# First edge stage of a four-layer graph network: radial matmuls set between the output matmuls, a ring of three banks, and the clearing of the sums issued on ScalarE's queue

## The chip, the cores and the metric

One core of a Trainium2 chip runs the whole kernel. The time is the device time of one execution in microseconds (us), the median of 3 runs.

## What is computed

Four graph layers run one after the other on 50000 nodes with 160 features (64 scalars, 32 vectors of three) and 25000 edges sorted by target node. The first layer is an attention layer:

```
x = _layernorm(x + _L0_gnn_ref(x, edge_attr_16, edge_attr_4, ...), axis=-1)
...
s_n, v_n = _equiv_layernorm(s, v, gamma_s, beta_s, gamma_v)
msg_s = (s_n @ Ws_src)[src] + (s_n @ Ws_dst)[dst]
msg_v = jnp.einsum('ncx,cd->ndx', v_n, Wv_src)[src] + jnp.einsum('ncx,cd->ndx', v_n, Wv_dst)[dst]
w1 = rbf @ W_rbf
m1_s, m1_v = _cg_tp(msg_s, msg_v, y0, y1, w1[:, :CS], ...)
a = (m1_s @ W_alpha).reshape(e, H, AS_)
...
alpha = ex / (den[dst] + 1e-16)
...
agg = jax.ops.segment_sum(alpha * h, dst, num_segments=n)
```

For every edge the two nodes' rows are normalised and mixed into a message; the message is multiplied with the edge's four spherical components and with 224 radial weights (`rbf @ W_rbf`, 16 inputs); two sets of matmuls follow, a softmax over the edges of a node, and a sum into the node's row. The other three layers are of the same build without the attention.

## The kernel before

The kernel is written as one stream of instructions for each engine, with counted semaphores between them. Eight stages run in the order E0, N0, E1, N1, E2, N2, E3, N3: an edge stage and a node stage for each layer. An edge stage makes 50 trips of 4 x 125 edges, a node stage 98 trips of 4 x 128 nodes. The change touches E0 and the start of the program.

**One trip of E0.** POOL (GpSimd) gathers 8 blocks of 125 rows from x by the lists in `gidx` (L790), two trips ahead. DVE takes mean and variance of the scalars (`norm_stats`, tile `bst`, L1576 and L1580) and adds up squares (L1582) that ACT made of the vectors (`squares`, tile `sqv`, L958 and L959). POOL raises the variances to the power -0.5 (`inv_norms`, L829 and L830), DVE scales the rows (`norm_rows`, tile `XN`, L1592 and L1597). PE transposes XN in three chunks n0 to n2, multiplies them with the message weights `wm` (L1197 to L1199), and ACT copies the message out of PSUM (`MG`, L968). DVE multiplies it with the edge's components (`inputs`, L1474 to L1504: first `yc`, then tile `EE`). PE transposes EE. The radial weights of the trip come from PE too: `es_in` is transposed (`e`), and `radial_out` makes three chunks w0, w1, w2 with `fc2` (L1227), which ACT copies into `WT`. DVE multiplies transposed EE and WT (`products`, L1533). PE's `outputs` (L1253 to L1257) make two halves o0 and o1 in PSUM, which ACT copies into `O` (L1026). DVE's `first_outputs` (from L1608, tile `LK`) make the logits and the inputs E of the second matmuls; PE transposes those (t0 to t2) and, in the next trip, runs `second_outputs` (L1278 to L1280), which ACT copies (L1014). DVE's `attention` (L1641 to L1662) weights and sums up, and POOL scatters the rows into `agg` (L820).

**What sets the order.** Nothing but the order of each engine's stream and the waits in it. Chunks that PE leaves for ACT go through a ring `psR` of PSUM banks: `RING_E` (L108) gives the steps of a trip (10 in E0), `ring_step` (L238) the place of each chunk, and `ring_banks` the number of banks: 3 where the steps divide by three, otherwise 2. PE waits before it writes a bank that ACT has not emptied. In the kernel before, PE's order in a trip is e, second outputs, o0, o1, n0 to n2, messages, w0 to w2, t0 to t2, transposes of EE; ACT's copies follow it, and the squares for the trip after next stand last.

**Start of the program.** SP issues the load of `dst_i`, then `hrow_i` (one element to each of 125 x 125 places), three small `edge_i` loads, then the 89 loads of the weights (L634), a store of `runs` and `scatter_ids`, which DVE made from the target list, and after that store has landed (L639) the lists and inputs of trips 0 and 1 (L651 to L667). Then it waits for the weights and issues the clearing of `agg` (L675 to L678), and behind it the lists of trip 2:

```
sp.wait_ge(w_load, N_LOAD)
...
for i in range(24):
    sp.dma_start(az[i], zeros[:, :, :].broadcast_to((128, 4, 784))).then_inc(z_store, 16)
```

PE, ACT and DVE first work on the weights (PE L1143 on `wval`, DVE L1444 to L1449) when all of them have landed; only then do they come to the first trip. The first scatter waits for the clearing (`z_store`, L817).

Of the kernel before, what the change touches and what calls it, by code (L numbers as in the profile page):

```python
# [26 lines left out]
EP = 125  # L27
# [80 lines left out]
RING_E = {0: 10, 1: 6, 2: 6, 3: 9}  # L108
# [129 lines left out]
def ring_step(l, tr, what):  # L238

    k, n = int(what[1:] or 0), CHUNKS[l]
    if l == 0:
        lead = 7
        if what[0] == "t":
            return 0, lead + (0 if tr.g == ETRIPS - 1 else 7) + k
        if tr.g == 0:
            return None, {"n": 0, "e": 3, "w": 4}[what[0]] + k
# [12 lines left out]
    return -2, lead + 2 * n + k  # L262
# [21 lines left out]
def ring_inc(l, what):  # L284

    return 2 if l == 3 and what == "h" else 1
# [24 lines left out]
def gnn_kernel(nc, A, out):  # L311
# [4 lines left out]
    with ctx:  # L316
# [22 lines left out]
        zeros = sb("zeros", [128, 1, 784])  # L339
# [100 lines left out]
        AG = [sb(f"AG{q}", [NP, T, AW]) for q in range(NBUF)]  # L440
# [161 lines left out]
        N_CLEAR = len(cleared)  # L602
        N_LOAD = 16 * len(loads)
# [13 lines left out]
        def _(sp):  # L617

            sp.dma_start(dst_i[:, :], A["dst"].rearrange("(p t) -> p t", t=ET)).then_inc(g_load, 16)
            sp.dma_start(hrow_i[:, :], A["dst"].rearrange("(a p t) -> t a p", a=1, t=ET)[0]  # L620
                         .broadcast_to((EP, EP)), allow_slow_non_contiguous=True).then_inc(g_load, 16)

# [13 lines left out]
            sp.wait_ge(w_dve, GRAPH_STEPS)  # L636
            sp.dma_start(runs_d[:, :, :], runs[:, :, :]).then_inc(g_store, 16)
            sp.dma_start(scix_d[:, :], scix[:, :]).then_inc(g_store, 16)
            sp.wait_ge(g_store, 32)  # L639

            for l in range(4):
# [22 lines left out]
                def load_attrs(tr):  # L664
                    q = tr.q
                    sp.dma_start(y_in[q][:, :, :], y_v[tr.lin(1, 0)]).then_inc(S4["ldy"][q], 16)
                    sp.dma_start(kc[q][:, :, :], k_v[tr.lin(1, 0)]).then_inc(S4["ldy"][q], 16)  # L667

                for g in range(2):
# [95 lines left out]
        def _(gp):  # L765
# [3 lines left out]
            gp.memset(zeros[:, :, :], 0.0).then_inc(w_zero, 1)  # L769
# [12 lines left out]
            for l in range(4):  # L782
# [26 lines left out]
                def scatters(tr):  # L809
                    b = tr.b  # L810
                    wait(gp, S2["scid"][b], cnt2(ph, "scid", tr))
                    gp.sem_inc(go, 1)
                    wait(gp, S["msg_done"], cnt(ph, "msg_done", tr))
                    gp.sem_inc(go, 1)
                    if tr.g == 0 and l == 0:

                        gp.wait_ge(z_store, 16 * 24)  # L817
# [114 lines left out]
        def _(ac):  # L932

            ac.wait_ge(w_zero, N_CLEAR + 1)
# [8 lines left out]
            for l in range(4):  # L943
# [18 lines left out]
                def norm_and_messages(tr):  # L962
# [3 lines left out]
                    evac(tr, "n2", ET_[2][:, :], 2 * CS, EC, ACT.Identity, scale=gs[:, 0:1], bias=bs[:, 0:1])  # L966
                    ac.wait_ge(S["ob_full"], ob_val(ph, tr, "M"))
                    ac.copy(MG[:, :, :].rearrange("p (b t) f -> p b (t f)", b=2), psO[0:EP, :, 0:2 * F])\  # L968
                      .then_inc(S["ob_evac"], 1)
# [8 lines left out]
                def radial_out(tr):  # L978
# [3 lines left out]
                    for c in range(nc_):  # L982
                        w = 96 if c == 2 else 128
                        evac(tr, f"w{c}", wT[tr.b][c][0:w, 0:EC], w, EC)
# [14 lines left out]
                if l == 0:  # L999
                    squares(Trip(0, 0))  # L1000
                    norm_and_messages(Trip(0, 0))
                    radial_in(Trip(0, 0))
                    radial_out(Trip(0, 0))
                    squares(Trip(0, 1))
# [13 lines left out]
                def first_trip(tr):  # L1018
# [3 lines left out]
                    if tr.has(-1, ETRIPS):  # L1022
                        second_outputs(tr.shift(-1))
                    for h in range(2):
                        ac.wait_ge(S["ob_full"], ob_val(ph, tr, f"o{h}"))
# [12 lines left out]
                    if tr.has(2, ETRIPS):  # L1038
                        squares(tr.shift(2))
# [101 lines left out]
        def _(pe):  # L1141
# [13 lines left out]
            for l in range(4):  # L1155
# [28 lines left out]
                def norm_and_messages(tr):  # L1184

                    pe.wait_ge(S["xn_done"], cnt(ph, "xn_done", tr))
                    for c in range(3):
# [4 lines left out]
                        last.then_inc(S["pe_ring"], 1)  # L1192
                    out_of_ring(tr, "n2")
# [8 lines left out]
                def radial_in(tr):  # L1202
# [6 lines left out]
                    last.then_inc(S["pe_ring"], 1)  # L1209
# [9 lines left out]
                def radial_out(tr):  # L1219

                    out_of_ring(tr, "h" if l else "e")
                    pe.sem_inc(pe_go, 1)
                    src = hidT[:, :] if l else esT[0:rad, :]
                    for c in range(nc_):
                        w = 96 if c == 2 else 128
                        bank = slot(tr, f"w{c}")
                        pe.matmul(bank[0:w, 0:EC], fc2[l][:, 128 * c:128 * c + w], src, start=True, stop=True)\  # L1227
                          .then_inc(S["pe_ring"], 1)

                def inputs_t(tr, E_, what):  # L1230

                    for c in range(nc_):
# [4 lines left out]
                        last.then_inc(S["f_done" if what is None else "pe_ring"], 1)  # L1237

                def outputs(tr):

                    pe.wait_ge(S["prod_done"], cnt(ph, "prod_done", tr, nc_))
                    w = EOW[l]
                    per_bank = 1 if l == 0 else 2
                    for j in range(T):
                        if j % (2 * per_bank) == 0:
                            if l == 0:
                                ob_free(ob_val(ph, tr, f"o{j // 2}"))
# [14 lines left out]
                if l == 0:  # L1262
                    norm_and_messages(Trip(0, 0))
# [19 lines left out]
                def first_trip(tr):  # L1283
# [5 lines left out]
                    if tr.has(-1, ETRIPS):  # L1289
                        second_outputs(tr.shift(-1))  # L1290
                    outputs(tr)
# [646 lines left out]
```

## Time and profile before

| | us |
|---|---|
| median of 3 runs (lowest, highest) | 5534.59 (5534.29, 5542.61) |
| the profiled execution: its own time | 5528.55 |
| its span, first to last instruction | 5526.8 |
| busy in the span: PE / DVE / POOL / ACT | 4073.6 / 3974.2 / 3492.9 / 2295.1 |
| E0: first products of trip 0, 1 and 49 | 126.53, 202.26, 1584.85 |
| from 202 to 1585 us: DVE / PE / POOL / ACT busy | 1185.66 / 1156.96 / 986.88 / 488.82 |
| from 202 to 1585 us: TensorE's granted clock | 0.79 |

A trip of E0 is read from one group of products (DVE L1533) to the next. A row of the timeline gives start, duration, engine, line, operation with output and inputs, and in brackets how long the engine stood idle before it and what it then waited for. SPq is SP's queue of DMA issues: the duration there is the time that the issue took on SP, not the transfer.

### The profile page before, as it was taken

To read this page: it belongs to the slowest core of one execution; us is meant where nothing else is said; L and a number is where in the kernel's file an instruction comes from. 1 tells how busy PE (TensorE), PEld (TensorE's weight loads), DVE (VectorE), ACT (ScalarE), POOL (GpSimd) and SP (SyncE) were. 2 spreads that over 40 slices of the span, in tenths; PEclk is the share of its full clock that TensorE was granted. 3 is DMA by queue.
4 is the path that set the end of the run, shared out by engine and by line. 5 is a ranking of instruction groups with operands and counts; after the bars stand their busy time and mean duration, and the time that the engine had idled before them with its cause. 6 is when DMAs were issued, how large, how long until landed. Compare 5 with 4: busy or idle time off the path is not lost.

```text
span 5526.8 us, 96494 instructions
## 1 busy us (share of the span) xinstructions
PE 4073.6 (74%) x19471; PEld 3025.4 (55%) x19471; DVE 3974.2 (72%) x14143; ACT 2295.1 (42%) x4753; POOL 3492.9 (63%) x4409
## 2 busy tenths in 40 slices
PE   1588888888866668777666667877666699997887
PEld 1466666666645554454455545544466455555665
DVE  2588888888869994444588865545688766665998
ACT  0233333333325553333244443333355544443777
POOL 2477777777734447888644458888556678785444
PEclk9787787778778787888766668888776699998999
DMA  5411111111118872222356542222477522223776
GB/s 172 154 35 35 37 35 35 35 36 36 35 40 227 235 217 56 53 53 53 87 178 182 174 131 53 55 54 55 144 210 213 167 58 62 61 62 101 235 235 206
DMA packets 760876, 594.36 MB, mean 108 GB/s; under 512 B 307759, under 2 KB 643135, under 8 KB 760720
## 3 DMA queue, kind: packets, MB, share of 16 engines
q1 hardware_dynamic: 603152, 449.29, 28.2%
q0 software_dynamic: 157568, 143.55, 11.0%
q14 instruction: 126, 1.03, 0.1%
q8 instruction: 30, 0.49, 0.0%
HBM read 361.87 MB, written 245.17 MB: 110 GB/s over the span
## 4 chain that ended last, share of the span: by engine, by line
DVE 34%; PE 20%; issue 17%; POOL 13%; DMA 7%; ACT 4%; SPq 3%; DVEq 1%; POOLq 1%; ACTq 0%
POOL agg L820 6%; PE ps L1143 5%; DVE nbs L1876 5%; PE ps L1227 3%; DVE AGN L1823 3%; DMA agg<-OUT,scid 3%; PE ps L1253 3%; DVE R L1852 3%; PE ps L1315 2%; POOL G L790 2%; DVE nmv L1883 2%; DMA es_in<-in_edge_attr 2%; DVE R L1864 2%; PE ps L1257 2%; SPq L678 2%
## 5 line engine op out<-in xcount | busy, mean ns | idle before, releaser
L820 POOL DMA_INDIRECT agg<-OUT,scid x800 | 1039.6, 1300 | 322.9 <-issue 254.2
L1533 DVE TENSOR_TENSOR PR<-ps,WT 128x500 f32<-128x500 f32 (+1 forms) x500 | 329.7, 676 | 709.3 <-PE ps L1315 688.9
L1372 PE MATMUL ps<-nwm,WT 128*128 128x128 f32 (+1 forms) x3136 | 590.8, 346 | 186.2 <-DVE R L1852 185.5
L1372 PEld LDWEIGHTS ps<-nwm,WT 128*128 128x128 f32 x3136 | 524.4, 243 | 277.9 <-DVE R L1852 233.0
L1253 PE MATMUL ps<-rb,PR 128*125 128x193 f32 (+2 forms) x1600 | 543.2, 427 | 96.4 <-ACT O L1014 43.0
L790 POOL DMA_INDIRECT G<-tab_a,gidx x400 | 519.6, 1299 | 135.8 <-issue 125.8
L790 POOL DMA_INDIRECT Y<-in_x,gidx x300 | 415.5, 1385 | 208.4 <-issue 208.4
L874 POOL TENSOR_TENSOR nrs<-nrs,mhalf 128x4 f32<-128x4 f32 x392 | 411.5, 1050 | 71.9 <-POOL nrs L873 71.9
L1143 PE MATMUL ps<-ident,es_in 125*16 125x125 f32 (+2 forms) x800 | 153.5, 328 | 346.5 <-DMA es_in<-in_edge_attr 341.8
L1876 DVE BATCH_NORM_STATS2 nbs<-R 128x6 f32<-128x160 f32 x1568 | 394.0, 314 | 13.5
L950 ACT ACTIVATE WT<-ps 128x500 f32<-128x500 f32 (+1 forms) x500 | 293.3, 587 | 251.8 <-PE ps L1227 251.8
L1143 PE MATMUL ps<-ident,X 128*128 128x128 f32 x1176 | 246.5, 349 | 192.0 <-ACT XR L1090 185.6
L1070 ACT ACTIVATE Y<-R,nrs 128x160 f32<-128x160 f32 x800 | 351.0, 515 | 78.7 <-POOL nrs L876 78.1
L1081 ACT COPY WT<-ps 128x640 f32<-128x640 f32 x392 | 270.2, 689 | 262.7 <-PE ps L1143 262.3
L1257 PE MATMUL ps<-ra,PR 128*125 128x97 f32 (+2 forms) x1600 | 377.1, 323 | 0.0
L1253 PEld LDWEIGHTS ps<-rb,PR 128*125 128x125 f32 x1600 | 302.6, 232 | 136.1 <-ACT O L1014 52.2
L1227 PE MATMUL ps<-hidT,fc 64*128 64x500 f32 (+1 forms) x700 | 342.4, 616 | 2.5 <-ACT hidT L950 2.5
L1143 PEld LDWEIGHTS ps<-ident,es_in 125*16 125x16 f32 (+2 forms) x800 | 75.4, 107 | 481.9 <-issue 465.3
L1315 PE MATMUL ps<-ET,wf 128*128 128x500 f32 (+1 forms) x700 | 332.4, 604 | 0.0
L873 POOL TENSOR_SCALAR nrs<-nmv 128x4 f32<-128x4 f32 x392 | 91.0, 232 | 381.7 <-DVE nmv L1883 363.2
L1257 PEld LDWEIGHTS ps<-ra,PR 128*125 128x125 f32 x1600 | 327.9, 229 | 0.0
L950 ACT ACTIVATE ET<-ps 128x500 f32<-128x500 f32 (+1 forms) x500 | 277.0, 584 | 108.8 <-PE ps L1143 108.7
(255 smaller groups left out, 10100.2 us busy)
## 6 DMA issues: line engine op xcount, KB each, us to landing
X<-tab_a SPq DMA_DIRECT2D x196, 322.0 KB, 3.7
agg<-zeros SPq DMA_DIRECT2D x24, 1568.0 KB, 19.1
AG<-agg SPq DMA_DIRECT2D x98, 384.0 KB, 3.1
tab_a<-Y SPq DMA_DIRECT2D x100, 322.0 KB, 4.3
AG<-agg SPq DMA_DIRECT2D x98, 328.0 KB, 4.5
AG<-agg SPq DMA_DIRECT2D x98, 324.0 KB, 3.8
AG<-agg SPq DMA_DIRECT2D x98, 322.0 KB, 3.5
X<-tab_b SPq DMA_DIRECT2D x98, 322.0 KB, 4.2
```

The source lines that it names most:

```text
L790: return gp.indirect_dma_start(dst[:, j, :], None, TABLE[l][:, :], bass.IndirectOffsetOnAxis(ap=ids[:, j:j + 1], axis=0))
L820: gp.indirect_dma_start(agg[:, :], bass.IndirectOffsetOnAxis(ap=scid[b][:, j:j + 1], axis=0), OUT[b][:, j, :], None, bounds_check=AROWS - ...
L874: c.step(gp.tensor_tensor(nrs[y][:, :, 0], nrs[y][:, :, 0], mhalf[:, 0:T], ALU.pow))
L950: ac.activation(dst, psR[0:rows, pos % R_, 0:cols], func, **kw)\
L1070: last = ac.activation(Y[tr.m][:, j, 0:F], R[y][:, j, 0:F], ACT.Identity, bias=nrs[y][:, j, 1:2], scale=nrs[y][:, j, 0:1])
L1143: return pe.transpose(dst, src, ident[0:parts, 0:parts])
L1227: pe.matmul(bank[0:w, 0:EC], fc2[l][:, 128 * c:128 * c + w], src, start=True, stop=True)\
L1253: pe.matmul(dst[:, o:o + w], PR[0][:, at], rb[l][:, :], start=True, stop=True)
L1257: last = pe.matmul(dst[:, o + 96:o + w], PR[1][:, at], ra[l][:, :], start=False, stop=True, skip_group_check=True)
L1315: pe.matmul(psF[0:w, c, 0:EC], wf[0:w, 0:w], ET_[c][0:w, :], start=True, stop=True)\
L1372: pe.matmul(NPO[b][:, j // 2, o + 32:o + w], NT[b][:, j * NP:(j + 1) * NP], nwm[l][:, :], start=l < 3, stop=True, skip_group_check=l == 3)
L1876: ins = ve.bn_stats(nbs[:, j, :], r[:, j, 0:F])
```

## The change

Two things change, the trip of E0 and the start.

In the trip, `radial_out` is taken apart. PE makes chunk w0 of the next trip ahead of o0, w1 ahead of o1, and w2 between the three transposes of XN and the messages. ACT copies in the same order, and its squares for the trip after next move from the trip's end to a place ahead of the message's copy. The ring has 12 steps (e and t0 count two), and with that three banks. The statistics on POOL and DVE stay where they were. In the prologue the squares of trip 1 come right behind those of trip 0.

At the start, `hrow_i` and the clearing are issued on ACT's queue. The source of zeros is no longer a tile of 784 columns but the whole of the buffers `AG` (now one tile of 4608 columns, cleared by POOL), and there are 17 transfers in rows of 18432 bytes where there were 24 in rows of 3136 bytes. The clearing no longer waits for the weights. On SP the lists and inputs of trips 0 and 1 come ahead of the weights, and only the loads of `runs` for these trips stay behind the store.

```diff
-RING_E = {0: 10, 1: 6, 2: 6, 3: 9}
+RING_E = {0: 12, 1: 6, 2: 6, 3: 9}
...
-        lead = 7
+        lead = 8
...
-        return -1, lead + {"e": 0, "n": 1, "w": 4}[what[0]] + k
+        return -1, lead + {"e": 1, "w0": 2, "w1": 3, "n0": 4, "n1": 5, "n2": 6, "w2": 7}[what]
...
-    return 2 if l == 3 and what == "h" else 1
+    return 2 if (l, what) in ((3, "h"), (0, "e"), (0, "t0")) else 1
...
-        AG = [sb(f"AG{q}", [NP, T, AW]) for q in range(NBUF)]
+        AGall = sb("AG", [NP, NBUF * T * AW])
...
-            sp.dma_start(hrow_i[:, :], A["dst"].rearrange("(a p t) -> t a p", a=1, t=ET)[0]
-                         .broadcast_to((EP, EP)), allow_slow_non_contiguous=True).then_inc(g_load, 16)
...
-            sp.wait_ge(w_zero, 1 + N_CLEAR)
-            for dst, src in loads:
-                sp.dma_start(dst, src, allow_slow_non_contiguous=True).then_inc(w_load, 16)
...
                 for g in range(2):
                     load_idx(Trip(0, g))
                     load_radial(Trip(0, g))
-                    load_attrs(Trip(0, g))
+                    load_y(Trip(0, g))
                 if l == 0:
-                    sp.wait_ge(w_load, N_LOAD)
-                    az = agg.rearrange("(p i) f -> p (i f)", p=128).rearrange("p (i k f) -> i p k f", k=4, f=784)
-                    for i in range(24):
-                        sp.dma_start(az[i], zeros[:, :, :].broadcast_to((128, 4, 784))).then_inc(z_store, 16)
+                    sp.wait_ge(w_zero, 1 + N_CLEAR)
+                    for dst, src in loads:
+                        sp.dma_start(dst, src, allow_slow_non_contiguous=True).then_inc(w_load, 16)
+                    sp.wait_ge(w_dve, GRAPH_STEPS)
+                    sp.dma_start(runs_d[:, :, :], runs[:, :, :]).then_inc(g_store, 16)
+                    sp.dma_start(scix_d[:, :], scix[:, :]).then_inc(g_store, 16)
+                    sp.wait_ge(g_store, 32)
+                for g in range(2):
+                    load_runs(Trip(0, g))
...
+            ac.dma_start(hrow_i[:, :], A["dst"].rearrange("(a p t) -> t a p", a=1, t=ET)[0]
+                         .broadcast_to((EP, EP)), allow_slow_non_contiguous=True).then_inc(g_load, 16)
+            ac.wait_ge(w_zero, N_CLEAR + 2)
+            az = agg.rearrange("(p i) f -> p (i f)", p=128)
+            for i in range(Z_DMAS):
+                lo, hi = i * Z_PER * AW, min((i + 1) * Z_PER, Z_ROWS) * AW
+                ac.dma_start(az[:, lo:hi], AGall[:, 0:hi - lo]).then_inc(z_store, 16)
...
                     for h in range(2):
+                        if tr.has(1, ETRIPS):
+                            radial_chunk(tr.shift(1), h)
                         ac.wait_ge(S["ob_full"], ob_val(ph, tr, f"o{h}"))
...
                     if tr.has(1, ETRIPS):
-                        norm_and_messages(tr.shift(1))
-                        radial_out(tr.shift(1))
+                        norm_t(tr.shift(1))
+                        radial_chunk(tr.shift(1), 2)
+                    if tr.has(2, ETRIPS):
+                        squares(tr.shift(2))
+                    if tr.has(1, ETRIPS):
+                        messages_out(tr.shift(1))
...
                     inputs_t(tr)
-                    if tr.has(2, ETRIPS):
-                        squares(tr.shift(2))
...
+                                if tr.has(1, ETRIPS):
+                                    radial_chunk(tr.shift(1), j // 2)
+                                if j == 0 and tr.has(1, ETRIPS):
+                                    pe.wait_ge(S["prod_done"], cnt(ph, "prod_done", tr, nc_))
                                 ob_free(ob_val(ph, tr, f"o{j // 2}"))
...
                     if tr.has(1, ETRIPS):
-                        norm_and_messages(tr.shift(1))
-                        radial_out(tr.shift(1))
+                        norm_t(tr.shift(1))
+                        radial_chunk(tr.shift(1), 2)
+                        messages_in(tr.shift(1))
```

ACT in a steady trip, before (from the copies of o0 and o1 to the trip's end; `WT` are the radial chunks, `sqv` the squares, `MG` the message):

```order
L1026 COPY O<-ps 125x576 x2
L1029 ACTIVATE SG<-O 125x384
L950 ACTIVATE ET<-ps,gamma_v 96x500 x2
L950 ACTIVATE ET<-ps,beta_s,gamma_s 128x500
L968 COPY MG<-ps 125x640
L950 ACTIVATE WT<-ps 128x500 x2
L950 ACTIVATE WT<-ps 96x500
L1036 ACTIVATE pc<-dd 125x32
L950 ACTIVATE ET<-ps 128x500 x2
L950 ACTIVATE ET<-ps 96x500
L958 ACTIVATE sqv<-Y 125x384
L959 ACTIVATE sqv<-GD 125x384
```

The same piece of ACT's stream now:

```order
L960 ACTIVATE WT<-ps 128x500
L1046 COPY O<-ps 125x576
L960 ACTIVATE WT<-ps 128x500
L1046 COPY O<-ps 125x576
L1049 ACTIVATE SG<-O 125x384
L960 ACTIVATE ET<-ps,gamma_v 96x500 x2
L960 ACTIVATE ET<-ps,beta_s,gamma_s 128x500
L960 ACTIVATE WT<-ps 96x500
L968 ACTIVATE sqv<-Y 125x384
L969 ACTIVATE sqv<-GD 125x384
L980 COPY MG<-ps 125x640
L1060 ACTIVATE pc<-dd 125x32
```

The radial copies have moved ahead of o0, o1 and the message, and the two squares stand ahead of the message's copy instead of behind the last transposes.

PE in a steady trip now, from the last matmul of o1 to the first of the messages (`fc_0` are the radial weights, `wm` the message weights):

```order
L1292 MATMUL ps<-ra,PR 125x192
L1165 MATMUL ps<-ident,XN 96x125 x8
L1165 MATMUL ps<-ident,XN 128x125 x4
L1254 MATMUL ps<-esT,fc_0 96x500
L1221 MATMUL ps<-wm_vs,ET 125x96
L1222 MATMUL ps<-wm_vd,ET 125x96
L1223 MATMUL ps<-wm_s,ET 125x64
```

Here w2 stands ahead of the messages; before, all three radial matmuls followed the messages.

ACT's first rows now, at the program's start:

```order
L937 DMA hrow_i<-in_dst 125x125x1
L943 DMA agg<-AG 128x4608 x16
L943 DMA agg<-AG 128x1536
L946 ACT_TABLE_LOAD
L946 COPY wvt<-ps 64x96
L947 COPY wvt<-ps 64x32
```

Before, ACT's stream began with the table load; the DMAs ahead of it are new on this engine.

## Rows read from the trace of the kernel before

**Rows 1.** DVE's waits, 202 to 1585 us: us in total, times, longest us.

```profile
DVE XN L1592 <- POOL lrs L830: 76.0, 48, 1.8
DVE lst L1582 <- ACT sqv L959: 24.9, 14, 2.9
...
DVE LK L1608 <- ACT O L1026: 8.0, 13, 0.8
```

**Rows 2.** Timeline of DVE, one steady trip.

```profile
865.40 1.84 DVE L1533 TENSOR_TENSOR PR<-ps,WT 128x500 f32<-128x500 f32 x3 [0.23 <-DVE lst L1582]
868.80 0.98 DVE L1592 TENSOR_SCALAR XN<-Y,lst,lrs 125x64 f32<-125x64 f32 x4 [1.56 <-POOL lrs L830]
...
886.38 0.17 DVE L1474 COPY yc<-y_in 125x16 f32<-125x16 f32 x1
...
893.17 1.85 DVE L1533 TENSOR_TENSOR PR<-ps,WT 128x500 f32<-128x500 f32 x3 [0.21 <-PE ps L1143]
```

**Rows 3.** Timeline of PE in that trip.

```profile
869.67 0.75 PE L1253 MATMUL ps<-rb,PR 128*125 128x288 f32 x2 [0.89 <-ACT O L1014]
...
872.72 0.75 PE L1253 MATMUL ps<-rb,PR 128*125 128x288 f32 x2 [0.73 <-ACT O L1026]
...
878.53 0.45 PE L1197 MATMUL ps<-wm_vs,ET 96*125 96x96 f32 x2 [0.93 <-ACT ET L950]
...
881.29 3.05 PE L1227 MATMUL ps<-esT,fc 16*128 16x500 f32 x6
```

**Rows 4.** Timeline of POOL, the last gather of that trip.

```profile
881.64 1.21 POOL L790 DMA_INDIRECT Y<-in_x,gidx  x1 [0.30 <-issue]
```

**Rows 5.** Timelines round the products of trip 1 and trip 49.

```profile
195.91 1.22 POOL L790 DMA_INDIRECT Y<-in_x,gidx  x1 [0.30 <-issue]
...
199.50 0.53 ACT L958 ACTIVATE sqv<-Y 125x384 f32<-125x384 f32 x1 [46.60 <-DMA Y<-in_x,gidx]
...
200.34 0.56 ACT L950 ACTIVATE esT<-ps 16x500 f32<-16x500 f32 x1
...
202.26 1.84 DVE L1533 TENSOR_TENSOR PR<-ps,WT 128x500 f32<-128x500 f32 x3
...
1584.85 0.68 DVE L1533 TENSOR_TENSOR PR<-ps,WT 128x500 f32<-128x500 f32 x1 [1.19 <-PE ps L1143]
```

**Rows 6.** SP's queue and POOL at the start.

```profile
1.53 19.64 SPq L625 DMA_DIRECT2D edge_i<-in_dst  x1
...
77.60 90.14 SPq L678 DMA_DIRECT2D agg<-zeros  x24
...
6.88 0.75 POOL L769 MEMSET zeros<- 128x784 f32 x1
```

**Rows 7.** Timelines of PE and DVE, weights' landing to trip 0's products.

```profile
69.10 0.34 PE L1143 MATMUL ps<-ident,wval 96*64 96x96 f32 x1 [69.10 <-DMA nwr<-in_L_gnn_Wpv]
...
96.08 1.11 DVE L1576 BATCH_NORM_STATS2 bst<-Y 125x6 f32<-125x64 f32 x8 [21.96 <-DMA Y<-in_x,gidx]
...
104.70 1.87 DVE L1592 TENSOR_SCALAR XN<-Y,lst,lrs 125x64 f32<-125x64 f32 x8 [5.76 <-POOL lrs L830]
...
117.75 0.18 DVE L1474 COPY yc<-y_in 125x16 f32<-125x16 f32 x1 [10.03 <-ACT MG L968]
...
125.55 0.95 DVE L1582 TENSOR_REDUCE lst<-sqv 125x8 f32<-125x768 f32 x1 [2.04 <-ACT sqv L959]
```

**Rows 8.** Timeline of PE between trip 0 and trip 1.

```profile
184.44 0.99 PE L1143 MATMUL ps<-ident,es_in 125*16 125x125 f32 x4 [30.23 <-DMA es_in<-in_edge_attr]
```

**Rows 9.** DMA (packets, MB, share; us to landing): 104-150, 84-104, 38-69 us.

```profile
q1 hardware_dynamic: 6000, 18.24, 101.7%
...
q1 hardware_dynamic: 1987, 6.04, 85.8%
...
Y<-in_x,gidx POOLq DMA_INDIRECT x8, 8.0
...
DMA packets 3406, 0.20 MB, mean 6 GB/s; under 512 B 3391, under 2 KB 3391, under 8 KB 3405
```

More of the change, by code:

```diff
@@ L439, in gnn_kernel @@
         X = [sb(f"X{q}", [NP, T, XW]) for q in range(NBUF)]
-        AG = [sb(f"AG{q}", [NP, T, AW]) for q in range(NBUF)]
+        AGall = sb("AG", [NP, NBUF * T * AW])
+        AG = [AGall[:, q * T * AW:(q + 1) * T * AW].rearrange("p (t f) -> p t f", t=T) for q in range(NBUF)]
         XA = [sb(f"XA{q}", [NP, T]) for q in range(NBUF)]
@@ L602, in gnn_kernel @@
         N_CLEAR = len(cleared)
+        Z_ROWS, Z_PER = AROWS // 128, NBUF * T
+        Z_DMAS = -(-Z_ROWS // Z_PER)
         N_LOAD = 16 * len(loads)
@@ L768, in _ @@
                 gp.memset(t[:, :], 0.0).then_inc(w_zero, 1)
-            gp.memset(zeros[:, :, :], 0.0).then_inc(w_zero, 1)
+            gp.memset(AGall[:, :], 0.0).then_inc(w_zero, 1)
             gp.memset(ident[:, :], 0.0).then_inc(w_zero, 1)
@@ L1000, in _ @@
                     squares(Trip(0, 0))
-                    norm_and_messages(Trip(0, 0))
+                    squares(Trip(0, 1))
+                    norm_t(Trip(0, 0))
+                    messages_out(Trip(0, 0))
                     radial_in(Trip(0, 0))
                     radial_out(Trip(0, 0))
-                    squares(Trip(0, 1))
                 else:
@@ L1023, in first_trip @@
                         second_outputs(tr.shift(-1))
+                    if tr.has(-1, ETRIPS) and tr.has(1, ETRIPS):
+                        wait(ac, S["prod_done"], cnt(ph, "prod_done", tr.shift(-1), nc_))
                     for h in range(2):
+                        if tr.has(1, ETRIPS):
+                            radial_chunk(tr.shift(1), h)
                         ac.wait_ge(S["ob_full"], ob_val(ph, tr, f"o{h}"))
@@ L1208, in radial_in @@
                         last = tr_(bank[0:rad, j * EP:(j + 1) * EP], es_in[b][:, j * rad:(j + 1) * rad], EP)
-                    last.then_inc(S["pe_ring"], 1)
+                    last.then_inc(S["pe_ring"], ring_inc(l, "e"))
                 def radial_hidden(tr):
@@ L1222, in radial_out, with radial_chunk @@
                     pe.sem_inc(pe_go, 1)
+                    for c in range(nc_):
+                        radial_chunk(tr, c)
+                def radial_chunk(tr, c):
                     src = hidT[:, :] if l else esT[0:rad, :]
[L1224 to L1228, printed above, removed]
+                    w = 96 if c == 2 else 128
+                    bank = slot(tr, f"w{c}")
+                    pe.matmul(bank[0:w, 0:EC], fc2[l][:, 128 * c:128 * c + w], src, start=True, stop=True)\
+                      .then_inc(S["pe_ring"], 1)
                 def inputs_t(tr, E_, what):
@@ L1236, in inputs_t @@
                             last = tr_(bank[0:w, j * EP:(j + 1) * EP], E_[:, j, 128 * c:128 * c + w], EP)
-                        last.then_inc(S["f_done" if what is None else "pe_ring"], 1)
+                        if what is None:
+                            last.then_inc(S["f_done"], 1)
+                        else:
+                            last.then_inc(S["pe_ring"], ring_inc(l, f"t{c}"))
                 def outputs(tr):
-                    pe.wait_ge(S["prod_done"], cnt(ph, "prod_done", tr, nc_))
                     w = EOW[l]
                     per_bank = 1 if l == 0 else 2
+                    if l or tr.g == ETRIPS - 1:
+                        pe.wait_ge(S["prod_done"], cnt(ph, "prod_done", tr, nc_))
                     for j in range(T):
@@ L1262, in _ @@
                 if l == 0:
[L1263 removed]
+                    norm_t(Trip(0, 0))
+                    messages_in(Trip(0, 0))
                 radial_in(Trip(0, 0))
@@ L1290, in first_trip @@
                         second_outputs(tr.shift(-1))
+                    if tr.has(1, ETRIPS):
+                        out_of_ring(tr.shift(1), "e")
+                        pe.sem_inc(pe_go, 1)
                     outputs(tr)
                     if tr.has(1, ETRIPS):
-                        norm_and_messages(tr.shift(1))
-                        radial_out(tr.shift(1))
+                        norm_t(tr.shift(1))
+                        radial_chunk(tr.shift(1), 2)
+                        messages_in(tr.shift(1))
                     pe.wait_ge(S["e2_done"], cnt(ph, "e2_done", tr))
```

31 lines of the change are left out of this document (18 added, 13 removed).

## The prediction, made before the change was run

> **What bounds the kernel now.** I read the busy times by stretch first (in the table above): from 202 to 1585 us DVE is the busiest engine, 1185.66 of 1383 us or 86%, so a trip of E0 is bounded by DVE and by what DVE waits for. The list of DVE's waits shows three that matter [rows 1]: in every trip 1.6 us for POOL's power (76.0 us in 48 trips), in 14 trips for ACT's squares (24.9 us), in 13 trips for ACT's copy of the outputs (8.0 us). Then I read one trip without the last two [rows 2]: from products to products 893.17 - 865.40 = 27.77 us. Over all, trips 1 to 49 take 1584.85 - 202.26 = 1382.6 us [rows 5], 28.80 each. The start was read last: products of trip 0 begin at 126.5 us [rows 7], of trip 1 only at 202.26 [rows 5], 76 us later, because the inputs of trip 2 stand behind the clearing in SP's queue and PE waits 30.23 us for them [rows 8]. PE's row at 69.10 shows the wait for the weights, DVE's at 96.08 and ACT's at 199.50 the waits for gathers whose lists were loaded late [rows 5, 7]. The time is measured to about 0.2%, or 11 us; less than that is no change.
>
> **The trip: what is removed.** Squares no longer stand behind the last transposes, so DVE's 24.9 us for them go. PE's three radial matmuls, 3.05 us for six passes, so 1.02 us a chunk [rows 3], move into gaps in which PE now waits for ACT: w0 into 0.89 us, w1 into 0.73, w2 into 0.93 [rows 3]. I cost w0 and w2 at nothing, covered by these gaps; w1 overhangs by 0.3 us, and o1 comes that much later. Without the cover the price of each is the whole 1.02 us, and it lands on the output copy. A third bank lets PE run on; nothing in the waits shows PE held by the ring, so I give it nothing.
>
> **The trip: what is added.** On ACT the message's copy now stands behind the squares, and those wait for gathers. POOL starts the trip's last gather 881.64 - 865.40 = 16.24 us behind the products [rows 2, 4]. From such a start to the squares it is 199.50 - 195.91 = 3.59 us, and the two squares take 200.34 - 199.50 = 0.84 [rows 5]. The copy of the message and its signal cost about 0.7 us (an estimate: one copy of 640 columns beside 0.5 for a square of 384 [rows 5]). So the message is there 21.4 us behind the products, where DVE takes it up at 886.38 - 865.40 = 20.98 [rows 2]: a new wait of 0.4 us in every trip. Trips with a late output copy have no such wait, but their old one (8.0 / 13 = 0.6 us on average, 0.8 at most [rows 1]) grows by w1's 0.3 to 0.9 or 1.1. Together: 48 trips times 0.45 to 0.8 are 22 to 38 us, less the 24.9 + 8.0 of before, gives -11 to +5.5. I take **-3**. The 1.6 us for the power stay, since statistics keep their order.
>
> **The start: what moves.** Call T the time at which all weights have landed. Before, T is 69.10 [rows 7]. From T the chain is: weights worked on until 96.08 - 21.96 = 74.12, 5.0 us; statistics from 96.08 to 104.70 - 5.76 = 98.94, 2.9 us; power 3.6 us (in a steady trip, 868.80 less 865.40 - 0.23 [rows 2]); rows, transposes and message from 104.70 to 117.75, 13.05 us; from there to the products 125.55 + 0.95 - 117.75 = 8.75 us, less the 2.04 us for the squares of trip 1, which come first now [rows 7]. That is T + 31.2 for trip 0, and with one trip of 28.2 us **T + 59.4** for trip 1. Gathers of trips 0 and 1 and the lists of trip 2 no longer stand in this chain: their loads are ahead of the weights or off the clearing's queue. The break-even is T = 202.26 - 59.4 = 142.9.
>
> **Where T falls.** SP loses the 19.64 us for which it stood behind the `hrow_i` load [rows 6]; ACT takes that over and can start clearing at about 22 us. POOL's longer memset (4608 columns where 784 took 0.75 us [rows 6], 4.4 us by the same rate) is done by then and costs nothing. SP's loads start at about 7 us, when POOL has cleared their tiles (its row at 6.88 [rows 6]). Between 21.2 and 69.1 us 89 loads went out and landed [rows 6, 7], 0.54 us each, so 28 of them are out when clearing starts and 61 remain. Clearing is 24 x 128 x 4 x 784 x 4 bytes = 38.5 MB; alone it ran at 18.24 MB in 46 us = 397 GB/s [rows 9], so 97 us, to about 119. The price of a small load beside it no row shows directly. The nearest row: gathers beside the clearing kept pace with their issue, but landed 8.0 us after it instead of 3.6 [rows 5, 9], 4.4 us late. One engine of 16 moves an old piece of 3136 bytes in 0.126 us, so that is some 35 pieces; a new piece of 18432 bytes takes 0.743 us, and 35 of them 26 us. Lower bound: loads keep pace, T = 7 + 48 + 2 + 4.4 = 61. Upper bound: every small packet waits for one piece (3406 packets, 213 for each engine, in the last 31 us [rows 9], against 136 pieces in all), and T is the clearing's end, about 125. I take what lies between: each remaining load has one turn against one piece, 61 x 0.743 = 45 us, and the last has the lag in pieces: T = 22 + 45 + 26 + 1 = **94**. ACT now issues the clearing and could be held by it: SP's issues took 90.14 us [rows 6], so ACT would be free for its first copies at 112 at the latest, which acts like T = 112.
>
> The DMA issues of ACT and SP stay on one set of engines. The Trainium skill, page "DMA: Bandwidth & Descriptors", section "Queues, rings and completion order", says that each engine goes round its queues and drains a whole packet of several descriptors from one before it turns to the next. By that rule, with several pieces of clearing in a turn, the weights would be done only with the clearing, and the sum would give the 5514 of the second rival and not 5483; the gathers that kept pace beside the clearing [rows 9] speak against turns that long.
>
> **The sum.** Start: 94 + 59.4 - 202.3 = -49; trips -3; together -52. The profiled execution (5528.55) would come to 5477. It lies 6 us under the median 5534.59, which I carry along: **5483**, and between T = 83 and 115 with the trips' bounds some 5466 to 5510.
>
> **Rivals.**
> 1. *The loads keep pace with their issue.* T = 61, or 83 with the lag in pieces; the start gives -82 to -60, the time is 5450 to 5472. For it: gathers did keep pace [rows 9]. Against: pieces are six times as long.
> 2. *Packet against piece.* T = 125: -18 - 3 = -21, 5514. For it: the count of small packets above. In this case the change hardly does what it says: the clearing only moves from ahead of trip 2 to ahead of the weights.
> 3. *The output copy becomes the wait of every trip.* The granted clock averages 0.79 over these trips (table), so TensorE is at the lower of its two levels (1.2 and 2.4 GHz) for part of the time. PE stands idle longer at a trip's end once the radial matmuls are gone from there; if the lower level then covers the outputs of each trip, DVE waits 1.1 us for O in all 48 trips: 53 - 33 = +20 instead of -3, 5506. The 13 waits for O [rows 1] speak for it, the many trips without one against.
> 4. *Slower: the clearing takes longer beside the loads and holds the weights to its end.* Its place is T; it decides from T = 142.9, a rate of 329 GB/s. Beside gathers the clearing ran at 6.04 MB in 20 us = 302 GB/s [rows 9]: 22 + 127 + 4 = 153, so +11 at the start, and with the trips' upper bound of +5.5 the time is 5550. Against it: small loads carry few bytes.
>
> **How the numbers follow.** Forecast 0.33, rivals 0.20, 0.20, 0.08 and 0.19. Faster by over 0.2% means under 5523.5: forecast and rival 1 wholly, most of 2 (0.12 of 0.20) and of 3 (0.07), 0.72. Within 0.2%: the rest of 2 and 3 and the milder part of 4, 0.13. Slower: 0.15. The range reaches from rival 1's lower end, 5450, to 5546, which leaves out the worse half of rival 4 and what falls below rival 1.
>
> **What would show it.** In the profile after: PE's first matmul on the weights at 94 us (61 to 125 for rivals 1 and 2, over 143 for 4); products of trip 1 59 us behind it, without a wait for `es_in`; no DVE waits for squares; a new wait of DVE for the message's copy, about 0.4 us and nearly each trip; waits for the output copy of 0.9 us, in 13 trips (48 for rival 3). From trip 1 to 49 1372 to 1388 us. The prediction is wrong if T is outside 83 to 115, if trips shrink by over 0.3 us because gathers land ahead of the squares' place, or if a wait that I have not named takes the place of the squares'.

## The result and the profile after

The changed kernel takes 5521.07 us (median of 8 runs, 5517.29 to 5528.27) against 5538.93 for the kernel before in the same runs (5534.29 to 5547.66): 0.9968 of it, 95% interval 0.9957 to 0.9979, or 12 to 24 us less. The forecast was 52 us less, so the direction held and the size did not. The time lies near the second rival (T = 125, 5514).

The start, first. SP's queue of DMA issues in the changed kernel: start, time of the issue, line.

```profile
22.47 0.47 SPq L674 DMA_DIRECT2D wm_s<-in_L_gnn_Ws_dst  x1
...
45.30 1.45 SPq L674 DMA_DIRECT2D r2b<-in_L_gnn_Wv_vlin  x1
...
68.85 3.44 SPq L674 DMA_DIRECT2D r2b<-in_L_gnn_Wv_vlin  x1
...
107.10 7.52 SPq L674 DMA_DIRECT2D nwr<-in_L_gnn_Wpv  x4
```

Most loads of a weight went out in 0.4 to 0.6 us before the clearing flowed, then in 1.2 to 1.7, later in up to 3.6. The last four took 7.52 us and were issued at 114.6. ACT issued the clearing:

```profile
10.83 64.25 ACTq L943 DMA_DIRECT2D agg<-AG  x17
```

Its queue let go of ACT at 75.08 us, long before the weights landed, so ACT's own issues held nothing up. PE's first matmul on the weights, where the row of before [rows 7] had 69.10:

```profile
127.48 0.34 PE L1165 MATMUL ps<-ident,wval 96*64 96x96 f32 x1 [127.48 <-DMA nwr<-in_L_gnn_Wpv]
```

T is **127.48** and not 94. DVE's timeline goes on from there:

```profile
159.41 1.46 DVE L1573 TENSOR_TENSOR PR<-ps,WT 128x500 f32<-128x500 f32 x2 [0.90 <-PE ps L1165]
...
173.97 0.42 DVE L1648 SCALAR_TENSOR_TENSOR LK<-O 125x256 f32<-125x256 f32 x1 [8.78 <-ACT O L1046]
...
189.26 1.84 DVE L1573 TENSOR_TENSOR PR<-ps,WT 128x500 f32<-128x500 f32 x3
...
1575.88 0.68 DVE L1573 TENSOR_TENSOR PR<-ps,WT 128x500 f32<-128x500 f32 x1 [1.19 <-PE ps L1165]
```

Products of trip 0 begin 31.9 us behind T, those of trip 1 29.85 us later, with 8.78 us of waiting for the output copy in trip 0 (3.45 in the trace of before). Trip 1 begins at 189.26 instead of 202.26, so the start gave 13.0 us. The wait of PE for `es_in` [rows 8] is gone. Trips 1 to 49 take 1575.88 - 189.26 = 1386.6 us instead of 1382.6.

What DVE waits for in those trips (us in all, times, longest):

```profile
DVE XN L1632 <- POOL lrs L833: 76.0, 48, 1.8
DVE LK L1648 <- ACT O L1046: 27.1, 38, 1.1
...
DVE yc L1514 <- ACT MG L980: 11.7, 30, 0.5
```

Of the rows of before [rows 1] the power stays, the squares are gone, the output copy went from 8.0 to 27.1, and the message's copy is new. One trip shows how. ACT:

```profile
926.22 0.58 ACT L960 ACTIVATE WT<-ps 96x500 f32<-96x500 f32 x1
931.87 0.53 ACT L968 ACTIVATE sqv<-Y 125x384 f32<-125x384 f32 x1 [5.07 <-DMA Y<-in_x,gidx]
...
932.72 0.67 ACT L980 COPY MG<-ps 125x640 f32<-125x640 f32 x1
```

PE in the same trip:

```profile
918.72 0.65 PE L1288 MATMUL ps<-rb,PR 128*125 128x288 f32 x2
...
920.87 0.75 PE L1288 MATMUL ps<-rb,PR 128*125 128x288 f32 x2
...
928.81 0.35 PE L1223 MATMUL ps<-wm_s,ET 128*125 128x64 f32 x2
933.17 2.94 PE L1165 MATMUL ps<-ident,E 125*128 125x125 f32 x12 [4.01 <-DVE E L1544]
```

DVE in the same trip:

```profile
912.07 1.84 DVE L1573 TENSOR_TENSOR PR<-ps,WT 128x500 f32<-128x500 f32 x3 [0.21 <-PE ps L1165]
...
923.91 0.42 DVE L1648 SCALAR_TENSOR_TENSOR LK<-O 125x256 f32<-125x256 f32 x1 [0.19 <-ACT O L1046]
...
933.42 0.18 DVE L1514 COPY yc<-y_in 125x16 f32<-125x16 f32 x1 [0.40 <-ACT MG L980]
...
940.23 1.85 DVE L1573 TENSOR_TENSOR PR<-ps,WT 128x500 f32<-128x500 f32 x3 [0.21 <-PE ps L1165]
```

PE's last message matmul ends at 929.2, 17 us behind the products at 912.07. ACT copies the message only at 932.72, because the squares ahead of it wait 5.07 us for gathers, and DVE takes it up 0.40 us late at 933.42. The output copy comes late too: LK waits 0.19 here, 0.71 on average over its 38 waits. PE stands idle for 4.01 us behind the messages, where before it still had radial matmuls to make.

### The profile page after: what moved, and what is told of

Read it like the earlier page. It is cut to its first block, busy times and chain, and to the rows that moved or that the text cites. A ratio compares the mean times of both kernels' runs of the same rounds, so it can differ in the third digit from the quotient of the medians.

```text
span 5521.1 us, 96619 instructions
## 1 busy us (share of the span) xinstructions
PE 4053.4 (73%) x19471; PEld 3044.4 (55%) x19471; DVE 3976.0 (72%) x14143; ACT 2290.0 (41%) x4753; POOL 3464.6 (63%) x4409
## 3 DMA queue, kind: packets, MB, share of 16 engines
q1 hardware_dynamic: 574850, 410.69, 26.5%
## 4 chain that ended last, share of the span: by engine, by line
DVE 31%; issue 23%; POOL 15%; PE 14%; DMA 9%; ACT 3%; SPq 3%; DVEq 1%; POOLq 1%; ACTq 0%
POOL agg L823 6%; DVE nbs L1916 5%; DMA agg<-OUT,scid 3%; PE ps L1165 3%; DVE AGN L1863 3%; POOL G L793 3%; DVE R L1892 3%; POOL Y L793 3%; PE ps L1288 2%; DVE nmv L1923 2%; PE ps L1355 2%; DMA es_in<-in_edge_attr 2%; SPq L674 2%; PE ps L1254 2%; DVE R L1904 2%
## 5 line engine op out<-in xcount | busy, mean ns | idle before, releaser
L823 POOL DMA_INDIRECT agg<-OUT,scid x800 | 1018.2, 1273 | 326.9 <-issue 251.6
L1165 PE MATMUL ps<-ident,E 125*128 125x125 f32 (+1 forms) x1300 | 240.7, 340 | 161.3 <-DVE E L1544 155.1
L960 ACT ACTIVATE esT<-ps 16x500 f32<-16x500 f32 (+2 forms) x200 | 115.6, 578 | 522.2 <-PE ps L1165 522.1
```

Of the source, the lines that this page charges most:

```text
L960: ac.activation(dst, psR[0:rows, pos % R_, 0:cols], func, **kw)\
L1165: return pe.transpose(dst, src, ident[0:parts, 0:parts])
```

## The experiments

All kernels compute the whole reference. The table has them beside the two kernels; T is the time of PE's first matmul on the weights, "trip 1" the start of its products, the ratio is to the kernel before.

| kernel | T | trip 1 | trips 1 to 49 | ratio (95% interval) |
|---|---|---|---|---|
| before | 69.10 | 202.26 | 1382.6 | 1 |
| changed | 127.48 | 189.26 | 1386.6 | 0.9968 (0.9957, 0.9979) |
| start_only | 126.33 | 183.78 | 1389.6 | 0.9973 (0.9964, 0.9982) |
| trips_only | 69.15 | 207.70 | 1384.7 | 1.0018 (1.0009, 1.0027) |
| small_pieces | 99.46 | 181.66 | 1381.8 | 0.9958 (0.9946, 0.9970) |
| pool_clear | 102.18 | 174.70 | 1386.2 | 0.9951 (0.9936, 0.9965) |
| message_first | 125.33 | 187.11 | 1358.1 | 0.9918 (0.9905, 0.9931) |
| squares_only | 125.41 | 183.65 | 1368.5 | 0.9969 (0.9943, 0.9995) |
| w1_later | 125.90 | 188.68 | 1349.7 | 0.9921 (0.9908, 0.9933) |
| late_clear | 54.28 | 157.28 | 1359.9 | 0.9872 (0.9858, 0.9886) |
| message_again | 125.66 | 183.62 | 1359.4 | 0.9918 (0.9905, 0.9932) |
| late_clear_w1 | 54.43 | 157.44 | 1349.0 | 0.9850 (0.9837, 0.9864) |
| before_again | 69.14 | 202.48 | 1384.7 | 1.000 (0.999, 1.001) |
| after_again | 125.53 | 186.67 | 1386.9 | 0.9972 (0.9960, 0.9983) |

**1. The two halves apart.** `start_only` keeps the trips of before and takes the hunks of the diff from the tile `AGall` to ACT's first DMAs; `trips_only` takes the rest.

```diff
start_only, against the changed kernel (the trips' code goes back with it):
-RING_E = {0: 12, 1: 6, 2: 6, 3: 9}
+RING_E = {0: 10, 1: 6, 2: 6, 3: 9}
trips_only, against the changed kernel (the start's order goes back with it):
-                ac.dma_start(az[:, lo:hi], AGall[:, 0:hi - lo]).then_inc(z_store, 16)
+                        sp.dma_start(az[i], zeros[:, :, :].broadcast_to((128, 4, 784))).then_inc(z_store, 16)
```

> The start of the changed kernel with the trips of the kernel before. Theory A (the gain comes from the start alone, the trips lose a little): weights land at 127 us, products of trip 1 at 189 to 191 us, trips 1 to 49 take 1382.6 us as before, the time is 13 to 18 us under the kernel before and up to 4 us under the changed kernel. Theory B (the trips gain too, and the one profiled execution hides it): 5 to 8 us under the kernel before only, and over the changed kernel.

> The trips of the changed kernel with the start of the kernel before. Theory A: products of trip 1 at 200 to 202 us, trips 1 to 49 take 1386 to 1388 us (waits for the output copy some 27 us and for the message's copy some 12 us in place of 25 us for squares and 8 for the output copy), the time is 0 to 5 us over the kernel before. Theory B: 5 to 12 us under it.

The start alone gives 10 to 20 us, as theory A had it; the trips alone cost 5 to 15. In the start-only profile the waits for squares are larger than in the profile of before:

```profile
DVE lst L1592 <- ACT sqv L969: 32.8, 17, 3.0
...
DVE LK L1618 <- ACT O L1036: 8.1, 13, 0.8
```

So DVE waited 32.8 us for squares here and 24.9 there with the same code of the trips. Two profiles of one kernel differ in these trips by 0.3 to 2.1 us (the repeats in the table), so the 7 us between 1382.6 and 1389.6 are more than that, and no run tells whether the new start has a part in them. `trips_only` has the trips' new waits without the new start: 24.8 us for the output copy and 14.2 for the message, none for squares. It also loses 5.4 us at trip 1, beyond theory A's bound. ACT's rows at that place:

```profile
199.53 0.53 ACT L958 ACTIVATE sqv<-Y 125x384 f32<-125x384 f32 x1 [56.94 <-DMA Y<-in_x,gidx]
...
200.38 0.67 ACT L970 COPY MG<-ps 125x640 f32<-125x640 f32 x1
```

The message of trip 1 waits behind the squares of trip 2, and with the old start their gathers land only at 199.5, behind the clearing. The new order of ACT thus costs more with the old start, and the halves do not add up: -15 and +10 against -18 together. The 5.4 us are part of this gap of 13; the rest is no more than the three intervals leave open.

**2. Why the weights land late.** Two edits change the clearing alone. A piece is one row of it, which a DMA engine moves as one packet. `small_pieces` clears in the old rows of 3136 bytes, still on ACT's queue; `pool_clear` lets POOL issue the large ones behind its first gathers.

```diff
small_pieces:
-                ac.dma_start(az[:, lo:hi], AGall[:, 0:hi - lo]).then_inc(z_store, 16)
+                ac.dma_start(az[i], AGall[:, 0:784]...broadcast_to((128, 4, 784))).then_inc(z_store, 16)
pool_clear:
-                ac.dma_start(az[:, lo:hi], AGall[:, 0:hi - lo]).then_inc(z_store, 16)
+                        gp.dma_start(az[:, lo:hi], AGall[:, 0:hi - lo]).then_inc(z_store, 16)
```

> The changed kernel, but the clearing on ACT's queue in the pieces of before: 24 transfers in rows of 3136 bytes. Theory A (each DMA engine takes one packet of the weights for one piece of the clearing, so the piece's size sets when the weights land): a small packet waits 0.13 us instead of 0.74, the weights land at 58 to 70 us. ACT is then held by its own issues until 100 to 112 us (SP's issues of the same pieces took 90 us), so the first work on the weights starts only there, products of trip 1 at 160 to 172 us, and the time is 17 to 29 us under the changed kernel. Theory B (a second issuing engine slows SP's issues from 0.5 to 1.3 us each, whatever the piece): the issues still last to 100 us and more, the weights land at 105 us or later, products of trip 1 not before 164 us.

> The changed kernel, with the clearing issued by POOL behind the gathers of trips 0 and 1, from about 38 us, in the same pieces of 18432 bytes. Theory A (pieces in flight delay each small packet by about one piece): SP's loads slow from 0.5 to over 1 us each from 38 us on though ACT issues nothing, weights land at 95 to 125 us. Theory B (two issuers of ACT and SP share something in issuing, and POOL's does not): the loads keep 0.5 us each, weights land at 55 to 65 us, products of trip 1 at 114 to 124 us.

The packets of the queues from 60 to 80 us (packets, MB, share of 16 engines), first in the changed kernel, where q10 is ACT's clearing and q1 are SP's loads:

```profile
q10 hardware_dynamic: 514, 8.53, 99.7%
q1 hardware_dynamic: 514, 0.02, 1.5%
```

514 against 514; 8.53 MB are 463 pieces of 18432 bytes, and the other 51 packets of q10 carry 4 bytes each. Where POOL issues the clearing, it is q0:

```profile
q0 software_dynamic: 522, 8.52, 99.6%
q1 hardware_dynamic: 522, 0.01, 1.5%
```

522 against 522. With small pieces:

```profile
q10 hardware_dynamic: 2620, 7.97, 101.3%
q1 hardware_dynamic: 858, 0.02, 2.5%
```

Here it is three pieces for one packet. Equal counts alone would also fit turns of several packets on either side. But the trace has the start and length of every packet, and put in order engine by engine (worked out from where one packet ends and the next starts) they alternate: from 60 to 80 us 490 of 502 turns of the loads in the changed kernel are single packets, and 501 of 511 in `pool_clear`. So with pieces of 18432 bytes the engines take one small packet for one piece, whichever engine issued the piece, and the loads are held to the clearing's pace: 514 packets in 20 us, or 25.7 in a us. In `pool_clear`, around the start of the clearing at 38.58 us and at the last loads, SP's queue reads

```profile
39.39 0.41 SPq L674 DMA_DIRECT2D r2b<-in_L_gnn_Wv_vlin  x1
39.85 1.52 SPq L674 DMA_DIRECT2D r2x<-in_L_gnn_Wv_vlin  x1
...
69.26 5.15 SPq L674 DMA_DIRECT2D nwr<-in_L_gnn_Wpv  x4
```

with ACT issuing nothing. All loads were issued at 74.41 us, and the last landed at 102.18: these 28 us belong to the turns and not to the issue. With small pieces the turns no longer bound the loads, and T falls by 28 us, but to 99 and not to the 58 to 70 of theory A. The last load is issued at 94.27 us there, 5 us ahead of T:

```profile
89.16 5.11 SPq L674 DMA_DIRECT2D nwr<-in_L_gnn_Wpv  x4
```

So what bounds it is SP's issue, 1.2 us for a load as theory B had it, though not for B's reason: in `pool_clear` POOL had issued its last piece at 47.62 us, no second engine issued clearing behind that, and SP's loads still took 1.2 us. A load's issue slows from 0.41 to 1.2 us and more as soon as clearing flows, whoever issued it. Both theories had one half of it. In `small_pieces` the time hardly gained, because ACT was held by its issues, as theory A had it:

```profile
10.83 107.24 ACTq L942 DMA_DIRECT2D agg<-AG  x24
```

PE's rows there, weights landed at 99.46, and then 20.02 us of waiting for ACT:

```profile
99.46 0.34 PE L1165 MATMUL ps<-ident,wval 96*64 96x96 f32 x1 [99.46 <-DMA nwr<-in_L_gnn_Wpv]
119.82 0.42 PE L1172 MATMUL ps<-wg,wvt 64*64 64x32 f32 x2 [20.02 <-ACT wvt L947]
```

**3. Clearing behind the weights.** `late_clear`, on top of `message_first` below, starts the clearing when the weights have landed.

```diff
             ac.copy(rb[0][0:32, 224:256], psR[0:32, 2, 0:32]).then_inc(w_act, 1)
+            ac.wait_ge(w_zero, N_CLEAR + 2)
+            clear(0, 7)
...
+                    clear(7, 11)
...
+                    clear(11, 14)
...
+                        clear(14, Z_DMAS)
```

> The message-first kernel, with the clearing started only when the weights have landed, and issued by ACT in four portions of 7, 4, 3 and 3 transfers that its queue can hold. Theory A (the clearing's pieces in flight slow SP's loads): loads alone go out at 0.5 us each, weights land at 54 to 58 us instead of 125, products of trip 1 at 112 to 120 us. The first scatter then waits for the clearing until 155 to 165 us and holds POOL, which gives back some 20 to 30 us. In all 40 to 55 us under the message-first kernel. Theory B (SP's loads are slow by themselves once ACT's hrow load or the gathers run beside them): weights not before 75 us, the time less than 30 us under.

T is 54.28, in theory A's bounds: the loads are slow only beside the clearing. The gain is 25 us by the ratios and not 40 to 55, since the lists of trip 2 now meet the clearing:

```profile
83.08 17.67 SPq L641 DMA_DIRECT2D gidx<-in_src  x1
100.79 16.65 SPq L643 DMA_DIRECT2D gidx<-in_dst  x1
```

Each of these issues took some 17 us. From 100 to 120 us the counts are 163 packets of the loads to 523 of the clearing, but by the same ordering the loads' packets lie on five of the 16 engines and alternate one to one there. POOL's first gather of trip 2 came 36 us late:

```profile
128.89 1.34 POOL L793 DMA_INDIRECT Y<-in_x,gidx  x1 [36.11 <-issue]
```

Trip 1 begins at 157.28 instead of 112 to 120. The price did not go away; it moved from the weights to the next small loads.

**4. What the trips lost.** `message_first` swaps two calls on ACT, `w1_later` on top of it moves w1 behind o1, and `squares_only` leaves the trips of before as they were, but for the place of the squares.

```diff
message_first:
-                    if tr.has(2, ETRIPS):
-                        squares(tr.shift(2))
                     if tr.has(1, ETRIPS):
                         messages_out(tr.shift(1))
+                    if tr.has(2, ETRIPS):
+                        squares(tr.shift(2))
w1_later (PE; ACT alike):
-                                if tr.has(1, ETRIPS):
-                                    radial_chunk(tr.shift(1), j // 2)
+                                if j == 0 and tr.has(1, ETRIPS):
+                                    radial_chunk(tr.shift(1), 0)
...
+                        radial_chunk(tr.shift(1), 1)
                         norm_t(tr.shift(1))
squares_only (on start_only):
                         radial_out(tr.shift(1))
+                    if tr.has(2, ETRIPS):
+                        squares(tr.shift(2))
```

> The changed kernel with ACT's message copy ahead of the squares, not behind them. Theory A (the message is ready 16.8 us behind the products and its copy waits only for squares whose gathers land at 19.8): DVE's 11.7 us of waits for the message go, the squares are still in time, nothing takes their place; trips 1 to 49 take 1373 to 1377 us, the time is 9 to 13 us under the changed kernel. Theory B (the wait only covers another, the late output copy or the squares): trips 1 to 49 stay at 1384 to 1388 us, the time within 3 us of the changed kernel.

> The message-first kernel with radial chunk w1 behind o1 instead of ahead of it, on PE and ACT. Theory A (w1 overhangs its gap and makes the output copy late): DVE's waits for the output copy fall from 17 us to 5 to 10 us, the message is still in time, trips 1 to 49 take 1345 to 1352 us instead of 1358, the time is 6 to 13 us under the message-first kernel. Theory B (the copy is late because TensorE runs at its lower level at the trip's start): the waits stay at 14 to 20 us, the time within 4 us of the message-first kernel.

> The new start with the trips of before, two banks and all radial matmuls behind the messages; only ACT's squares move, from the trip's end to behind the radial copies. Theory A (the place of the squares was the fault of the trips before, and the radial split brings nothing): the 33 us of waits for squares go, waits for the output copy stay at 8 us, trips 1 to 49 take 1352 to 1360 us, the time is within 6 us of the message-first kernel. Theory B (the split is needed to give ACT and PE the time): waits for the squares or for the transposes stay at 15 us or more, trips 1 to 49 take over 1368 us, the time is over 10 us above the message-first kernel.

> The message-first kernel once more, as the base for the next one. Theory A (its gain is real and does not hang on one execution): trips 1 to 49 take 1355 to 1362 us, the time is 28 to 40 us under the changed kernel, 0.9905 to 0.9931 of the kernel before. Theory B (the first profile caught a favourable execution): trips 1 to 49 over 1370 us in this profile.

`message_first` takes 1358.1 us for its trips, 28.5 less than the changed kernel, and 1359.4 when profiled again; both theories had it too small. DVE's waits:

```profile
DVE XN L1632 <- POOL lrs L833: 76.0, 48, 1.7
...
DVE LK L1648 <- ACT O L1046: 17.1, 29, 1.2
```

The wait for the message is gone. The output copy's fell from 27.1 to 17.1 as well, with a mean granted clock of 0.82 in these trips against 0.77 in the changed kernel (0.79 in its second profile), so TensorE spent less of them at the lower of its two levels (1.2 and 2.4 GHz). The rows by stretch (length; busy time and instructions of PE, PE's weight loads, DVE, ACT, POOL; granted clock; share and rate of the DMA engines), the changed kernel's first:

```profile
189.00:1576.00 1387.00, 1145.52 (x5660) 921.00 (x5659) 1184.66 (x3921) 485.49 (x862) 959.99 (x664) 0.77 0.16 35
```

```profile
187.00:1545.00 1358.00, 1100.09 (x5659) 877.17 (x5657) 1177.82 (x3920) 488.98 (x862) 991.58 (x664) 0.82 0.16 36
```

That the clock brought the copies forward was not isolated. In the second pair of profiles the 27.5 us are 15.2 of waits for the message, 4.0 for the output copy and 5.2 by which DVE's copies into EE ran shorter (19.0 to 13.8 us in all; in the first pair 16.8 to 13.7, while its copies into E grew by 2.3); 3 us stay without a name.

With w1 behind o1 the wait for the output copy falls to

```profile
DVE LK L1650 <- ACT O L1046: 4.8, 11, 1.0
```

and trips 1 to 49 to 1349.7 us, as theory A had it, at a granted clock of 0.85; the time (0.9921) did not show it, 0.9918 being the base. With the late clearing it may have: `late_clear_w1` is at 0.9850 and `late_clear` at 0.9872, with intervals that overlap a little.

`squares_only` scatters (runs from 5490 to 5561 us); by the ratios it lies 28 us above `message_first`, on theory B's side. Its trips take 1368.5 us:

```profile
DVE LK L1618 <- ACT O L1036: 18.6, 30, 1.0
DVE PR L1543 <- PE ps L1153: 10.4, 27, 1.8
DVE tmp L1651 <- ACT O L1024: 6.8, 13, 1.1
```

By these single profiles the place of the squares alone gave 21 of the 31 us by which `message_first` is ahead of `start_only`, and the split of the radial matmuls with its third bank the other 10, in part by fewer waits for PE and its copies. DVE waits 18.6 us for the output copy here, although no radial matmul stands ahead of it, where theory A had 8; no run tells why.

**5. All together, and both kernels again.**

> Clearing started after the weights have landed, message ahead of squares, and radial chunk w1 behind o1, all together. Theory A (the shorter trips of the w1 edit count in the time): trips 1 to 49 take 1348 to 1353 us, products of trip 1 at 155 to 159 us as with the late clearing alone, the time is 25 to 32 us under the message-first kernel. Theory B (the w1 edit saves nothing outside its profile): 12 to 20 us under the message-first kernel.

> The kernel before, unchanged, profiled a second time. Theory A (the profile that the prediction was made from caught a short execution): trips 1 to 49 take 1386 to 1391 us here instead of 1382.6, with 30 us or more of waits for squares instead of 24.9, and the span is 5531 us or more; products of trip 1 again at 201 to 204 us. Theory B (executions of E0 are alike, and the difference between profile and median lies behind E0): trips 1 to 49 within 2 us of 1382.6.

> The changed kernel, unchanged, profiled a second time. Theory A: products of trip 1 at 187 to 191 us, trips 1 to 49 take 1383 to 1389 us, the span is 5516 to 5523 us; over E0 the change gains 13 to 22 us against the second profile of before. Theory B: the same 9 us as between the first two profiles.

The best kernel takes 0.9850 of the time before (5454.22 us), 38 us under the message-first kernel in the same runs, where theory A had 25 to 32. The repeats gave 1384.7 us for the trips of before, 29.0 of it for squares, and 1386.9 for the changed ones. Up to trip 49 the change gains 1584.85 - 1575.88 = 9.0 us by the first pair of profiles and 1587.14 - 1573.57 = 13.6 by the second. Neither theory of `before_again` held: its trips took 2.1 us more than in the first profile, and its span was 5522.3 us, not 5531; that execution, 5524.13 us, is shorter than every unprofiled one of the kernel before.

## Why the prediction missed, step by step

- **Where T falls** is the step that failed. It said that each remaining load has one turn against one piece, 61 x 0.743 = 45 us. The runs show one turn for each *packet*: 514 to 514, in turns of one. A load has many packets, and the upper bound in the same paragraph (213 packets for each engine against 136 pieces, T about 125) was the answer: between the first piece and the last, at 123.7 us, 3018 packets of SP's queue ran, 189 for each engine, and T is 127.48. The forecast took a value between the bounds without a row for it. The second part of that step, loads issued at 0.54 us each, failed too: 1.2 us and more beside the clearing.
- On the rule of the Trainium skill, page "DMA: Bandwidth & Descriptors", section "Queues, rings and completion order": that engines go round the queues is what the trace shows. Turns that drain several descriptors would bring the late T too, as the prediction had it, but here 490 of 502 turns hold one packet, and for this kernel the measurement decides.
- The same page, section "Issuing engines are not separate DMA queues", says that DMAs of different issuers interleave on the same engines. The trace agrees: ACT's clearing and POOL's both ran one to one with SP's loads.
- **The chain behind T** was 31.2 + 28.2; measured 31.9 + 29.85. No run isolates the 2.4 us more. Trip 0's wait for the output copy, which the rows of before left out, grew from 3.45 to 8.78 us; the granted clock was 0.70 from 159 to 174 us, where it was 1.00 from 126 to 137 in the trace of before, and two of trip 1's radial chunks now stand among the outputs' matmuls.
- **The clearing** itself was to end at about 119 us; its last piece ended at 123.7, having begun at 26.5 instead of 22.
- **Trips.** Squares' waits gone: right. A wait of 0.4 us for the message: right in size and mechanism, 0.39 each, though in 30 trips (11.7 us) and not in nearly all. Waits for the output copy: mis-sized, 27.1 us in 38 trips where 13 trips with 0.9 to 1.1 were put. The third rival, 48 trips of 1.1, was nearer in the number of trips but not in us. Most of such waits come with the place of w1, to which the prediction gave an overhang of 0.3 us: on `message_first` they are 17.1 us with w1 ahead of o1 and 4.8 with w1 behind it (`w1_later`). The sum of the trips, -3 with bounds -11 and +5.5, measured +4.0 and, in the second pair, +2.2.
- **The sum.** With T = 127.5 in place of 94, the prediction's own sum is 33 us less gain, which is -19 and a time of 5516, against -18 measured. That it meets the runs so closely is partly luck: its chain and its trips were each some us too short, and the profiles show only -9.0 and -13.6 up to trip 49. The band beside the forecast, 5466 to 5510, comes to 5464 to 5512 by its own terms.
- **Rivals.** The second happened. The fourth did not: the clearing moved at 426 GB/s beside the loads (8.53 MB in 20 us), not 302. The first is excluded by T.

What stays open: over E0 the two pairs of profiles show 9.0 and 13.6 us, the runs 12 to 24. Both profiled executions of before were shorter than its median by more than 6 us, those of the changed kernel were not. That would make a difference of profiles smaller than one of medians, but no run here tells why.

## What to carry to other kernels

Before a large transfer is moved ahead of small loads that everything waits for, count packets against pieces on each DMA engine: where they took turns here, small packets ran at the pace of the pieces, whichever engine issued those. A copy that is ready should not stand behind work that waits for a transfer: one swap of two calls on ACT brought more than the whole change. Where a term lies between two bounds far apart, the bound that has a count behind it deserves the forecast.

## What the runs showed of the hardware

SP's issue of a weight's load took 0.4 to 0.6 us in most rows without the clearing and 1.2 us and more while the clearing was in flight, with 18432-byte pieces from ACT or POOL and with 3136-byte pieces from ACT alike. ACT was held by issuing the same 38.5 MB for 64 us in large pieces and for 107 us in small ones, while POOL issued the large ones in 9.04 us:

```profile
38.58 9.04 POOL L846 DMA_DIRECT2D agg<-AG  x17
```
